# Attention of layer 0: four heads weighted by one burst of four column tiles, in every second turn

## The chip, the cores and the metric

The kernel runs on one core of one Trainium2 chip. The metric is the time of one execution on the device, in microseconds (us), and lower is better. The engines are called by the profile's names: PE is TensorE (PEld are its weight loads), DVE is VectorE, ACT is ScalarE, POOL is GpSimd, SP is the engine that starts the DMAs.

## The reference

Two transformer layers over eight sequences of 256 tokens and 512 features. The change lies in the attention of layer 0. It has 32 query heads of 16 features, and eight key and value heads, each of which serves four query heads:

```python
xq = (x @ Wq).reshape(b, s, N_HEADS, HEAD_DIM)       # 8 x 256 x 32 x 16
xk = (x @ Wk).reshape(b, s, N_KV_HEADS, HEAD_DIM)    # 8 x 256 x 8 x 16
xv = (x @ Wv).reshape(b, s, N_KV_HEADS, HEAD_DIM)
xk = jnp.repeat(xk, N_REP, axis=2)                   # N_REP = 4
xv = jnp.repeat(xv, N_REP, axis=2)
scores = jnp.einsum('bqhd,bkhd->bhqk', xq, xk) / math.sqrt(HEAD_DIM)   # causal mask
probs = jax.nn.softmax(scores.astype(jnp.float32), axis=-1)
out = jnp.einsum('bhqk,bkhd->bqhd', probs, xv).reshape(b, s, N_HEADS * HEAD_DIM)
return out @ Wo
```

After it come a residual and a layer norm, the feed-forward part of layer 0 (a 512 x 512 product and eight small experts whose weights are a sparsemax), another norm, and then the attention and the feed-forward part of layer 1, which the change does not touch.

## The kernel before

Layer 0 is one function, `layer0`, in which each engine has its own program; they meet only at semaphores. Tiles of layer 0 are named l_... in the profile, those of layer 1 a_... and f_....

A *batch* b is one sequence, 0 to 7. In a batch, PE, ACT and DVE go through 16 *turns* i, each for two heads (a pair); two turns in a row, an even one and an odd one, are the four heads that share one value head g = i // 2. The order of work is written out by hand in the function `batch` of each engine. The rest of the work, called *filler* here, is put between the steps of the turns by the same lists: the projections, rotations and stackings of the next batch (`heads`), and the output product, the norms and the feed-forward part of the batch before (`tails`). Batch 0 has no tails and batch 7 no heads. Batches 2 to 6 are one loop body on PE and DVE (`Fori(2, B - 1)`).

In turn i of PE stand, in this order:

- `turn` (L309, L310, L313): six transposes of the exponentials `p` of pair i into two PSUM banks. It waits for the exponentials (`exp_done`).
- filler, in some turns also `turn_group` (L338), which turns the finished output of four heads.
- `scores` for pair i + 2 (L301, L302). It writes the banks that the transposes of turn i used, so it waits until ACT (`pT0_done`, L629, 512 columns) and DVE (`pT1_done`, L842, 256 columns) have copied them to `pT`.
- `weigh` for pair i (L327, L330): the values `V` of the value head (32 columns, one of them ones for the sum) times `pT`. Head h of pair i writes the 32 PSUM partitions from 32 j, j = 2 (i % 2) + h, so that each head is a column tile of its own of PE's array, and four heads fill the bank `OB`. Both operands are fp32, and the trace shows two matmul records for each call.

`pT` has two buffers, one for even and one for odd pairs. ACT, in turn i: the copy of the four-head output `ot` when it is complete (`group`, L634), the copy L629 of pair i, then the four exponentials of pair i + 1 (L622), then filler. DVE, in turn i: mask and minimum of the scores of pair i + 1 (`mask_scores`, L835, four operations), the copy L842 of pair i, the division of the last four heads (`group`, L850, L852, signals `o_out`), then filler: rotations L800 to L802, norms, and in turn 10 `sparsemax` (L908 to L924). POOL stacks the rotated queries of the next batch (L132, L135, L137) and does other elementwise filler (L1103, L1108).

The semaphore `pv_done` counts weighed pairs. ACT and DVE wait for it before they overwrite a buffer of `pT`, ACT before it copies `ot`, and before it sets the next batch's `V`.

Of the kernel before, what the change touches and what calls it, by code (L numbers as in the profile page):

```python
# [32 lines left out]
def layer0(nc, xT_in, x_in_t, w_qkv, w_o, w_base, w_lr, w_lb, b_base_row, b_router_row, cos_t, sin_t, mask_t, ident_t,  # L33
# [4 lines left out]
    H, G, HD, E, R = 32, 8, 16, 8, 16  # L38
    HP, NP = HD // 2, H // 2
# [3 lines left out]
    with ExitStack() as ctx:  # L43
# [3 lines left out]
        def sem(name):  # L47
            return ctx.enter_context(nc.semaphore("l0_" + name))

        def pair(name, shape):  # L50
# [45 lines left out]
        exp_done, p_turned, pT0_done, pT1_done, pv_done, ot_done = (  # L96
            sem("exp_done"), sem("p_turned"), sem("pT0_done"), sem("pT1_done"), sem("pv_done"), sem("ot_done"))
        o_turned, rinv_done, o_out, oT_turned, oT_hi, oT_lo = (
            sem("o_turned"), sem("rinv_done"), sem("o_out"), sem("oT_turned"), sem("oT_hi"), sem("oT_lo"))
# [12 lines left out]
        def wait(eng, semaphore, value, total=None):  # L112

            if isinstance(value, int):
                if total is not None:
                    value = min(value, total)
                if value <= 0:
                    return
            eng.wait_ge(semaphore, value)
# [94 lines left out]
        def _(pe):  # L214
# [100 lines left out]

            def weigh(n, i):

                N, st, g = NP * n + i, i % 2, i // 2
                wait(pe, pT0_done, N + 1)
                wait(pe, pT1_done, N + 1)  # L320
                if i == 0:
                    wait(pe, v_set, n + 1)
                if i % 2 == 0:
                    wait(pe, o_out, G * n + g)
                for h in range(2):
                    j = 2 * (i % 2) + h
                    pe.matmul(bank[VC * j:VC * (j + 1), OB, 0:S], V[:, 0, g], pT[:, st, h * S:(h + 1) * S], start=True, stop=False)  # L327
                for h in range(2):
                    j = 2 * (i % 2) + h
                    mm = pe.matmul(bank[VC * j:VC * (j + 1), OB, P:S], V[:, 1, g], pT[:, st, 4 * P + h * P:4 * P + (h + 1) * P],  # L330
                                   start=False, stop=True)
                mm.then_inc(pv_done, 1)

            def turn_group(n, g):

# [89 lines left out]
            def batch(b, heads, tails):  # L425

                m, n, first = b - 1, b + 1, isinstance(b, int) and b == 0
                for i in range(NP):
# [92 lines left out]
                    if i == 12:  # L521
                        if heads:
                            turn_queries(n, 0, 1)
                    weigh(b, i)
                    if i == 0:
                        if tails:
# [1609 lines left out]
```

## Time and profile before

| | us |
|---|---|
| median of 3 runs | 2332.35 |
| lowest, highest | 2330.53, 2336.29 |
| the profiled execution, span from first to last instruction | 2333.2 |
| PE busy in it | 2210.4 (95%) |
| DVE, ACT, POOL busy in it | 1603.0, 1072.6, 795.9 |
| layer 0's turns in it: first `turn`, last `weigh` | 42.6 to 605 |

The span is the time of the profiled execution; the table has nothing else around it. A busy share says how long an engine had at least one instruction under way. It does not say what the engine was waiting for in the rest, nor whether a faster instruction would end anything sooner: for that the order of single instructions in a turn has to be read.

### The profile page before, as it was taken

To read this page: it belongs to the slowest core of one execution; us is meant where nothing else is said; L and a number is where in the kernel's file an instruction comes from. 1 tells how busy PE (TensorE), PEld (TensorE's weight loads), DVE (VectorE), ACT (ScalarE), POOL (GpSimd) and SP (SyncE) were. 2 spreads that over 40 slices of the span, in tenths; PEclk is the share of its full clock that TensorE was granted. 3 is DMA by queue.
4 is the path that set the end of the run, shared out by engine and by line. 5 is a ranking of instruction groups with operands and counts; after the bars stand their busy time and mean duration, and the time that the engine had idled before them with its cause. 6 is when DMAs were issued, how large, how long until landed. Compare 5 with 4: busy or idle time off the path is not lost. (4 is left out here: it accounts for less than half of the span.)

```text
span 2333.2 us, 45098 instructions
## 1 busy us (share of the span) xinstructions
PE 2210.4 (95%) x14400; PEld 1921.7 (82%) x14400; DVE 1603.0 (69%) x4994; ACT 1072.6 (46%) x2782; POOL 795.9 (34%) x621
## 2 busy tenths in 40 slices
PE   6899888988779999999999999999999999899998
PEld 4677666766579999999999999999999997788886
DVE  5577666767567777777777777777778886433336
ACT  3766656666334444444444444444444444222222
POOL 2444323431133443443443434434434333211011
PEclk8999989999889999999999999999999999999999
DMA  2100111012160000000000100000000000000001
GB/s 86 55 29 19 46 46 46 0 37 73 45 275 0 18 28 0 18 27 0 18 27 0 45 0 18 27 0 18 27 0 18 0 0 28 19 27 19 26 18 72
DMA packets 19868, 73.34 MB, mean 31 GB/s; under 512 B 2624, under 2 KB 3136, under 8 KB 17600
## 3 DMA queue, kind: packets, MB, share of 16 engines
q1 hardware_dynamic: 19776, 72.36, 8.8%
q8 instruction: 27, 0.44, 0.1%
q14 instruction: 65, 0.53, 0.1%
HBM read 55.57 MB, written 16.78 MB: 31 GB/s over the span
## 5 line engine op out<-in xcount | busy, mean ns | idle before, releaser
L1468 ACT ACTIVATE a_q_hi<-kept_rows 128x512 fp32r<-128x512 f32 x128 | 81.3, 635 | 403.2 <-POOL kept_rows L1270 401.1
L1455 ACT ACTIVATE kept_rows<-kept_rows,a_nmax 128x128 f32<-128x128 f32 (+1 forms) x512 | 227.0, 445 | 65.2 <-DVE a_nmax L1542 63.7
L26 PE MATMUL a_bank<-a_XT_hi,a_Wq_lo 128*128 (+1 forms) x896 | 253.6, 283 | 0.0
L24 PE MATMUL a_bank<-a_XT_hi,a_Wq_hi 128*128 (+1 forms) x896 | 253.6, 283 | 0.0
L25 PE MATMUL a_bank<-a_XT_lo,a_Wq_hi 128*128 (+1 forms) x896 | 253.6, 283 | 0.0
L1270 POOL TENSOR_TENSOR kept_rows<-kept_rows,a_tmp 128x512 f32<-128x512 f32 x127 | 164.5, 1295 | 191.4 <-DVE a_tmp L1562 191.4
L24 PE MATMUL a_bank<-a_Wo_hi,a_o_hi 128*128 128x512 f32 x512 | 205.5, 401 | 1.1 <-DVE a_o_lo L1520 1.1
L1668 POOL TENSOR_TENSOR a_k<-a_k,a_tmp 128x256 f32<-128x256 f32 x64 | 47.2, 738 | 452.2 <-DVE a_tmp L1562 452.2
L622 ACT ACTIVATE l_p<-l_p,l_nmax 128x256 f32<-128x256 f32 (+1 forms) x512 | 190.2, 447 | 22.9 <-DVE l_nmax L835 22.9
L26 PE MATMUL a_bank<-a_Wo_hi,a_o_lo 128*128 128x512 f32 x512 | 199.8, 390 | 0.0
L25 PE MATMUL a_bank<-a_Wo_lo,a_o_hi 128*128 128x512 f32 x512 | 199.5, 390 | 0.0
L1272 POOL TENSOR_TENSOR a_q_lo<-kept_rows,a_q_hi 128x512 fp32r<-128x512 f32 x127 | 164.8, 1297 | 94.6 <-ACT a_q_hi L1468 94.6
L835 DVE CUSTOM_DVE_ANT_0 l_p<-l_bank,kept_mask 128x256 f32<-128x256 f32 (+1 forms) x512 | 151.9, 353 | 38.6 <-issue 37.4
L1553 DVE TENSOR_SCALAR kept_rows<-kept_rows,a_rinv 128x128 f32<-128x128 f32 (+1 forms) x512 | 169.4, 389 | 4.5
L24 PEld LDWEIGHTS a_bank<-a_XT_hi,a_Wq_hi 128*128 128x128 f32 x896 | 172.0, 192 | 0.0
L25 PEld LDWEIGHTS a_bank<-a_XT_lo,a_Wq_hi 128*128 128x128 f32 x896 | 172.0, 192 | 0.0
L26 PEld LDWEIGHTS a_bank<-a_XT_hi,a_Wq_lo 128*128 128x128 f32 x896 | 172.0, 192 | 0.0
L1956 DVE TENSOR_TENSOR f_h_lo<-f_h,f_h_hi 128x512 fp32r<-128x512 f32 x64 | 47.2, 778 | 175.5 <-ACT f_h_hi L1875 175.3
L1520 DVE TENSOR_TENSOR a_o_lo<-a_bank,a_o_hi 128x512 fp32r<-128x512 f32 x128 | 88.2, 690 | 93.8 <-ACT a_o_hi L1443 83.0
L1542 DVE CUSTOM_DVE_ANT_0 kept_rows<-a_bank,kept_mask 128x128 f32<-128x128 f32 (+1 forms) x512 | 151.2, 351 | 0.6 <-PE a_bank L26 0.6
L1583 DVE TENSOR_TENSOR a_pT_lo<-a_bank,a_pT_hi 128x512 fp32r<-128x512 f32 x192 | 120.6, 683 | 26.8 <-ACT a_pT_hi L1475 26.8
L1561 DVE TENSOR_TENSOR a_tmp<-a_bank,kept_sin 64x512 f32<-64x512 f32 (+1 forms) x192 | 116.0, 604 | 2.6
(271 smaller groups left out, 6719.6 us busy)
## 6 DMA issues: line engine op xcount, KB each, us to landing
kept_stage<-w_attn SPq DMA_DIRECT2D x7, 1536.0 KB, 6.0
kept_stage<-w_attn SPq DMA_DIRECT2D x8, 1024.0 KB, 4.8
kept_raw<-w_ffn SPq DMA_DIRECT2D x8, 513.0 KB, 3.4
kept_rows<-xT SPq DMA_DIRECT2D x8, 512.0 KB, 5.7
l_X<-x SPq DMA_DIRECT2D x8, 512.0 KB, 4.0
x<-l_X SPq DMA_DIRECT2D x16, 256.0 KB, 2.0
x2T_hi<-kept_stage SPq DMA_DIRECT2D x8, 512.0 KB, 4.0
x2T_lo<-kept_stage SPq DMA_DIRECT2D x8, 512.0 KB, 5.2
```

The source lines that it names most:

```text
L24: pe.matmul(out, w[0], x[0], start=first, stop=False)
L25: pe.matmul(out, w[0], x[1], start=False, stop=False)
L26: return pe.matmul(out, w[1], x[0], start=False, stop=last)
L622: act.activation(t, t, ACT.Exp, bias=nmax[:, st, j:j + 1], scale=-1.0).then_inc(exp_done, 1)
L835: dve.tensor_tensor_reduce(t, src, msk, -SCALE, BIG, ALU.add, ALU.min, nmax[:, st, j:j + 1]).then_inc(masked, 1)
L1270: eng.tensor_tensor(q32[:, hs, :], q32[:, hs, :], tmp[:, hs, :], ALU.add).then_inc(q_rot, 1)
L1272: eng.tensor_tensor(q[1][:, hs, :], q32[:, hs, :], q[0][:, hs, :].bitcast(F32), ALU.subtract).then_inc(q_lo, 1)
L1455: act.activation(t, t, ACT.Exp, bias=nmax[:, j:j + 1], scale=-1.0, accum_out=rsum[:, j:j + 1]).then_inc(exp_done, 1)
L1542: dve.tensor_tensor_reduce(t, src, msk, -SCALE, BIG, ALU.add, ALU.min, nmax[:, j:j + 1]).then_inc(masked, 1)
L1553: dve.tensor_scalar(t, t, rinv[:, half * HG + h:half * HG + h + 1], None, ALU.mult).then_inc(p_ready, 1)
L1561: dve.tensor_tensor(tmp_t[0:64], src[64:128], s_lo, ALU.mult)
L1583: dve.tensor_tensor(pT[1][:, c], bank[:, S0 + i, :], pT[0][:, c].bitcast(F32), ALU.subtract).then_inc(pT_lo, 1)
```

## The change

`weigh` does nothing in an even turn. In an odd turn it weighs both pairs, so four heads in four column tiles: first the four matmuls of 256 columns, then the four of 128 columns. The waits move with it, and `pv_done` rises by 2 at once.

```diff
             def weigh(n, i):
 
-                N, st, g = NP * n + i, i % 2, i // 2
+                if i % 2 == 0:
+                    return
+                N, g = NP * n + i, i // 2
                 wait(pe, pT0_done, N + 1)
                 wait(pe, pT1_done, N + 1)
-                if i == 0:
+                if i == 1:
                     wait(pe, v_set, n + 1)
-                if i % 2 == 0:
-                    wait(pe, o_out, G * n + g)
-                for h in range(2):
-                    j = 2 * (i % 2) + h
+                wait(pe, o_out, G * n + g)
+                for j in range(4):
+                    st, h = j // 2, j % 2
                     pe.matmul(bank[VC * j:VC * (j + 1), OB, 0:S], V[:, 0, g], pT[:, st, h * S:(h + 1) * S], start=True, stop=False)
-                for h in range(2):
-                    j = 2 * (i % 2) + h
+                for j in range(4):
+                    st, h = j // 2, j % 2
                     mm = pe.matmul(bank[VC * j:VC * (j + 1), OB, P:S], V[:, 1, g], pT[:, st, 4 * P + h * P:4 * P + (h + 1) * P],
                                    start=False, stop=True)
-                mm.then_inc(pv_done, 1)
+                mm.then_inc(pv_done, 2)
```

Only PE's order changes. In an even turn of the loop body, turn 2, PE has before (rows of PE's instructions in program order, with the semaphores that each waits for):

```order
L301 MATMUL l_bank<-l_KZ,l_QT 128x512 [waits l0_pT1_done,l0_pT0_done]
L302 MATMUL l_bank<-l_KZ,l_QT 128x256
L327 MATMUL l_bank<-l_pT,l_V 32x256 [waits l0_o_out,l0_pT1_done,l0_pT0_done]
L327 MATMUL l_bank<-l_pT,l_V 32x256
L330 MATMUL l_bank<-l_pT,l_V 32x128 x2
L119 ISA
L309 MATMUL l_bank<-kept_ident,l_p 128x128 [waits l0_exp_done]
```

and now, at the same place:

```order
L301 MATMUL l_bank<-l_KZ,l_QT 128x512 [waits l0_pT1_done,l0_pT0_done]
L302 MATMUL l_bank<-l_KZ,l_QT 128x256
L119 ISA
L309 MATMUL l_bank<-kept_ident,l_p 128x128 [waits l0_exp_done]
L310 MATMUL l_bank<-kept_ident,l_p 128x128
```

The transposes of turn 3 now stand right behind the scores of pair 4, and the wait for `o_out` is gone from this place. In turn 3, an odd turn, PE has before:

```order
L302 MATMUL l_bank<-l_KZ,l_QT 128x256
L327 MATMUL l_bank<-l_pT,l_V 32x256 [waits l0_pT1_done,l0_pT0_done]
L327 MATMUL l_bank<-l_pT,l_V 32x256
L330 MATMUL l_bank<-l_pT,l_V 32x128 x2
L119 ISA
L309 MATMUL l_bank<-kept_ident,l_p 128x128 [waits l0_exp_done]
```

and now:

```order
L302 MATMUL l_bank<-l_KZ,l_QT 128x256
L328 MATMUL l_bank<-l_pT,l_V 32x256 [waits l0_o_out,l0_pT1_done,l0_pT0_done]
L328 MATMUL l_bank<-l_pT,l_V 32x256 x3
L331 MATMUL l_bank<-l_pT,l_V 32x128 x4
L119 ISA
L309 MATMUL l_bank<-kept_ident,l_p 128x128 [waits l0_exp_done]
```

The two pairs of matmuls of the even turn have joined the two of the odd turn, and `o_out` is waited for here. The lines L327 and L330 of before are L328 and L331 of the changed kernel.

## Rows read from the trace of the kernel before

**Rows 1.** Layer 0's turns: stretch, its length; PE, PEld, DVE, ACT, POOL busy; clock, DMA.
```profile
44.00:604.00 560.00, 506.64 (x3513) 377.49 (x3511) 381.32 (x1808) 361.04 (x871) 203.51 (x142) 0.95 0.11 37
```

**Rows 2.** Groups by line, 44 to 605 us, PE: busy, mean ns | idle before.
```profile
L327 PE MATMUL l_bank<-l_pT,l_V 128*32 128x256 f32 x512 | 84.2, 408 | 1.0 <-DVE l_Oat L852 1.0
...
L301 PE MATMUL l_bank<-l_KZ,l_QT 128*128 128x512 f32 x126 | 57.6, 457 | 41.5 <-DVE l_pT L842 36.7 <-ACT l_pT L629 4.3
```

**Rows 3.** Timeline, batch 4, turn 4 and the start of turn 5: start, length.
```profile
346.84 1.48 ACT L622 ACTIVATE l_p<-l_p,l_nmax 128x256 f32<-128x256 f32 x4
...
348.22 0.28 PE L302 MATMUL l_bank<-l_KZ,l_QT 128*128 128x256 f32 x1
348.43 0.63 PE L327 MATMUL l_bank<-l_pT,l_V 128*32 128x256 f32 x4
348.88 0.39 PE L330 MATMUL l_bank<-l_pT,l_V 128*32 128x128 f32 x4
349.20 0.33 PE L309 MATMUL l_bank<-kept_ident,l_p 128*128 128x128 f32 x1
```

**Rows 4.** Timeline, batch 4: an fp32 product on the whole array, and what follows.
```profile
366.48 2.12 PE L387 MATMUL l_bank<-l_Lr,l_x1T 128*128 128x136 f32 x16
368.35 0.48 PE L301 MATMUL l_bank<-l_KZ,l_QT 128*128 128x512 f32 x1
```

**Rows 5.** Timeline, batch 4, turn 2 to the scores of turn 3.
```profile
340.91 0.33 PE L309 MATMUL l_bank<-kept_ident,l_p 128*128 128x128 f32 x1
...
343.10 0.42 DVE L842 TENSOR_SCALAR l_pT<-l_bank 128x256 f32<-128x256 f32 x1
...
344.43 0.40 PE L301 MATMUL l_bank<-l_KZ,l_QT 128*128 128x512 f32 x1
```

**Rows 6.** Timeline, batch 4, turn 6 and the start of turn 7.
```profile
355.11 1.49 ACT L622 ACTIVATE l_p<-l_p,l_nmax 128x256 f32<-128x256 f32 x4
...
357.78 0.33 PE L309 MATMUL l_bank<-kept_ident,l_p 128*128 128x128 f32 x1
```

**Rows 7.** Timeline, batch 1, turn 0 and the start of turn 1.
```profile
105.91 1.49 ACT L622 ACTIVATE l_p<-l_p,l_nmax 128x256 f32<-128x256 f32 x4
...
107.97 0.27 PE L309 MATMUL l_bank<-kept_ident,l_p 128*128 128x128 f32 x1
```

**Rows 8.** Timeline, batch 4, turns 8 to 11, one engine each.
```profile
363.00 1.48 ACT L622 ACTIVATE l_p<-l_p,l_nmax 128x256 f32<-128x256 f32 x4
...
365.53 2.52 POOL L1103 TENSOR_TENSOR l_x1T_lo<-l_x1T,l_x1T_hi 128x512 fp32r<-128x512 f32 x2 [0.79 <-ACT l_x1T_hi L640]
...
373.07 2.41 POOL L137 TENSOR_TENSOR l_Qs<-kept_rows,l_Qs 128x1024 fp32r<-128x1024 f32 x1
...
373.27 2.24 DVE L914 TENSOR_TENSOR l_c<-l_c 128x16 f32<-128x16 f32 x1
...
379.19 0.68 PE L301 MATMUL l_bank<-l_KZ,l_QT 128*128 128x512 f32 x1 [1.25 <-DVE l_pT L842]
```

**Rows 9.** Timeline, batch 4, turn 13 and the start of turn 14.
```profile
387.51 0.28 DVE L835 CUSTOM_DVE_ANT_0 l_p<-l_bank,kept_mask 128x128 f32<-128x128 f32 x1
...
388.20 0.42 DVE L842 TENSOR_SCALAR l_pT<-l_bank 128x256 f32<-128x256 f32 x1 [0.39 <-PE l_bank L313]
388.48 1.49 ACT L622 ACTIVATE l_p<-l_p,l_nmax 128x256 f32<-128x256 f32 x4
...
390.06 0.33 PE L309 MATMUL l_bank<-kept_ident,l_p 128*128 128x128 f32 x1
```

**Rows 10.** Timeline, batch 4, turn 0.
```profile
329.18 0.42 PE L302 MATMUL l_bank<-l_KZ,l_QT 128*128 128x256 f32 x1
...
330.95 1.11 PE L352 MATMUL l_bank<-kept_ident,l_Oat 128*128 128x128 f32 x4
```

**Rows 11.** Stretches in turn 11 of batches 4 and 5, columns as in Rows 1.
```profile
379.28:382.69 3.41, 3.41 (x17) 2.11 (x17) 1.20 (x9) 1.89 (x5) 2.20 (x1) 0.50 0.00 0
455.00:458.00 3.00, 2.02 (x17) 1.40 (x18) 2.03 (x14) 2.89 (x8) 0.71 (x1) 1.00 0.00 0
```

## The prediction

> **What bounds the kernel now.** I first took the busy time of the stretch that holds layer 0's turns. PE is busy for 507 of 560 us, DVE for 381, ACT for 361, at a mean granted clock of 0.95 [rows 1]. So PE is the first suspect, but 53 us are idle, and the groups by line say where: most of it, 41.5 us, lies before the scores, L301, and DVE's copy L842 ended 36.7 us of that [rows 2]. A saving on PE is thus worth something only in turns where PE comes last. This has to be read turn by turn in the timeline, and I did so for every turn; batches 1 to 6 repeat one pattern, so one place of each kind stands in the rows.
>
> Turn 4 shows the kind where PE is last [rows 3]. ACT's four exponentials for pair 5 end at 346.84 + 1.48 = 348.32. The transposes that wait for them start at 349.20, because PE is still busy: the second score matmul starts at 348.22, the burst of `weigh` at 348.43. The transposes are 0.88 late, and behind them everything else of the turn.
>
> Turn 13 shows the other kind [rows 9]. The exponentials end at 388.48 + 1.49 = 389.97 and the transposes start at 390.06. So 0.09 to 0.10 behind ACT is as early as they can start.
>
> **What the change takes from an even turn.** From the second score matmul to the next transposes go 349.20 - 348.22 = 0.98 us [rows 3]. With the burst gone some time still lies between them: at most the 0.21 that L327 starts behind L302; I take 0.18, as no tile shape changes there any more. So PE gains 0.98 - 0.18 = **0.80 us in an even turn**, if nothing else holds it. Over 64 even turns this would be 51 us. The even turn's two heads must now fit elsewhere.
>
> **What it adds to an odd turn.** The four records of L327 start at 348.43 and L330 at 348.88: 0.45 us for four records of 256 columns [rows 3]. On the whole array an fp32 record of 136 columns takes (368.35 - 366.48) / 16 = 0.117 us, 0.86 ns a column [rows 4]. One after the other, four records of 256 columns would take 0.88. So the two column tiles already run side by side, at nearly twice the rate. No row shows four. The bounds: nothing, if four tiles run side by side as two do; and 0.45 + 0.22 = 0.67 us, if they run in pairs (0.22 is half of 0.45, for the 128 columns). I take nothing, because two tiles show no loss: 0.88 / 0.45 = 1.95.
>
> The Trainium skill, "TensorE: Matmul & The Clock Gate", section "Measured speedup vs the span model", gives a pack of tiles one matmul's time and about 4 ns for each further tile. By this the four heads cost 8 ns more than two, and the sum stays. The same table has 2.38 times for three column tiles, which speaks against it; that is a rival below.
>
> **The waits.** `pv_done` now comes for both pairs at the end of the odd turn. The copies of pair i + 2 to `pT` wait for it, but they also wait for the transposes of turn i + 2, which PE issues behind that burst. So no engine waits longer. The wait for `o_out` moves by a turn, and there only gets earlier than needed; before it cost PE 1.0 us, once [rows 2]. Scores of pair i + 2 waited for the same copies of pair i as `weigh`, so no wait for `pT` goes away.
>
> **How much of the 0.80 is left, turn by turn** (each is what DVE, ACT or PE, whichever is last, allows):
>
> - Turn 4: the exponentials allow 0.88 - 0.10 = **0.78** [rows 3].
> - Turn 6: exponentials end at 356.60, transposes start at 357.78, 1.18 later; all **0.80** [rows 6].
> - Turn 2: the transposes at 340.91 come 0.80 earlier, but the scores of turn 3, at 344.43, need DVE's copy, which ends at 343.52 and hangs on filler (a rotation), not on PE. A semaphore takes some 0.1, as behind the exponentials, so they could start 0.77 to 0.80 earlier; I take **0.77** [rows 5].
> - Turn 0, batches 1 and 2: exponentials end at 107.40, transposes start at 107.97; 0.57 - 0.10 = **0.47** [rows 7].
> - Turn 0, batches 3 to 6: ACT and DVE are late there at the head of the loop, PE has idled, and its clock is at the lower level. L302 to L352 takes 1.77 instead of 0.98 [rows 10]. Without the burst it is about 0.36, so 1.41 is saved at the low clock. If the low stretch then ends at the same moment, other work falls into it, and half of this is left. I take **0.70**, the lower end.
> - Turns 8 and 10: **nothing**. From turn 8's exponentials (363.00) a chain without a gap on POOL or DVE leads past both: ACT's copies of x1, POOL from 365.53 on, until L137 ends at 375.48; DVE's L914, a tiny operation that takes 2.24 us instead of some 0.2, ends just behind it at 375.51; then the masks, the copy L842, and at 379.19 the scores, for which PE has waited 1.25 us [rows 8]. Neither `weigh(8)` nor `weigh(10)` is in this chain. PE only waits longer.
> - Turn 12: the transposes of turn 13 come 0.80 earlier, but DVE's copy L842 can start only when the last mask L835 is done, at 387.79, so 0.39 to 0.41 earlier than its 388.20. The scores hang on it, and on them turn 14: **0.38** [rows 9].
> - Turn 14: the exponentials and DVE's norms pace this place; **nothing**.
>
> Batches 1 and 2: 0.47 + 0.77 + 0.78 + 0.80 + 0.38 = 3.20 each, 6.4 together. Batches 3 to 6: 0.70 instead of 0.47, 3.43 each, 13.7. Batches 0 and 7 have half the filler, and more of their turns look like turn 13; I give them half, 1.7 each, 3.4. Sum 23.5 us.
>
> **What is late next.** In turns 10 and 11 PE idles up to 1.6 us longer. In batch 4 its clock is 0.50 (1.2 GHz) for 3.41 us right behind that idle time, in batch 5 it stays 1.00 (2.4 GHz) [rows 11]. If batches 5 and 6 fall too, each loses up to half of 3.41, 1.7 us. I take off 1.5 in all. That leaves **22 us**: 2333.2 - 22 = 2311.2 for the profiled execution. The median of the runs is 0.85 below its span, so **2310.3 us**.
>
> **The rivals.**
>
> *Four tiles run only in pairs.* Then each burst of four is 0.67 longer. It costs this in the odd turns outside the chain of turns 8 to 11, six a batch: 8 x 6 x 0.67 = 32 us, against 22 saved: 2343 us, slower. For it: no row shows more than two tiles at once. Against it: two run at 1.95 times, with no loss. It decides once the burst is 22 / 48 = 0.46 us longer than before. Chance 0.09.
>
> *Four tiles share something.* If the rate of a tile falls a little as more run, the burst grows by a part of the 0.67. I take a quarter, 0.17 us; 48 bursts lose 8 us: 2318 us. For and against it stands the same as for the pairs. Chance 0.14. The Trainium skill's 2.38 times for three column tiles (same page and section) is 0.79 of three; kept for four, this would make the burst longer by about the same, an estimate from that page.
>
> *It is hidden.* The even turns' gain comes back as waits in more places than I found: for DVE, whose masks are back to back in turns 2 to 5, or as lower clock in all batches. Then 2326 to 2338, no change that can be told. For it: 36.7 us of PE's waits already are for DVE [rows 2]. Against it: turns 4 and 6, which have gaps on both other engines. Chance 0.10.
>
> *More is kept.* Turn 0 keeps 1.41 in batches 3 to 6 (2.8 more), batches 0 and 7 keep as much as the others (3), POOL's and DVE's collision falls shorter as the ops meet otherwise (up to 2.24 - 0.2, six times, 12). Together up to 18: about 2295. Chance 0.12.
>
> *My forecast*, 2304 to 2317: 0.55.
>
> **The numbers.** A difference below 0.3%, 7 us, can't be told from no change here. Forecast, shared loss and more kept are all below 2325: 0.55 + 0.14 + 0.12 = 0.81 faster; hidden 0.10 same; pairs 0.09 slower. The range 2298 to 2328 leaves out the pairs, part of the hidden, and the best of more kept.
>
> **What would show it.** In the profile after, the 512 records of 256 columns come in 64 bursts of eight; from the first of them to L331 it is 0.45 us, as before, and 0.5 to 0.9 in the rivals. In turn 4 the transposes start 0.10 behind the exponentials. In turn 3 the scores start 0.1 to 0.15 behind L842. From turn 8's exponentials to turn 11's scores it is still 16.2 us, and PE's idle time before the latter grows. POOL, DVE and ACT busy times stay. Layer 0's turns get 20 to 25 us shorter and layer 1 keeps its length. Wrong it would be if bursts grow, if the collision of L914 with POOL changes its length, or if the clock is low for more stretches than before.

## The result, and the profile after

| | before | after |
|---|---|---|
| runs, median (range), us | 2333.36 (2329.84 to 2336.29), 6 runs | 2311.7 (2307.7 to 2324.34), 6 runs |
| profiled execution, span, us | 2333.2 | 2307.1 |
| PE busy, us | 2210.4 | 2158.8 |
| DVE / ACT / POOL busy, us | 1603.0 / 1072.6 / 795.9 | 1601.4 / 1071.5 / 795.1 |

The ratio of the times is 0.9921 with a 95% interval of 0.9899 to 0.9943: **faster by 0.8%**, 13 to 24 us by the interval. The two medians lie 22 us apart. The 2310.3 us of the prediction lie 1.4 us from the median; for the profiled execution 2311.2 was forecast and 2307.1 measured. The runs after are spread more widely than those before (16.6 us against 6.5), and one of the experiments shows where the spread lies.

Four engines did the same work in the same number of instructions; only PE's busy time fell, by 51.6 us. That is close to the 51 us that the prediction named as the most that could come out of it, and less than half of it reached the end. The last turn of layer 0 starts at 577.05 instead of 602.42, 25.4 us earlier. Of this, 0.8 us lies ahead of the first turn, where the change does nothing, so the turns themselves are 24.6 us shorter; the part behind them kept its length within 0.8 us.

Lines from L327 on stand one lower after the change: L842 is now L843, L327 is L328, L622 is L623.

Layer 0's turns, as [rows 1]: the stretch, its length, busy time of PE, PEld, DVE, ACT and POOL, granted clock, DMA.

```profile
42.00:577.00 535.00, 455.45 (x3496) 353.62 (x3496) 378.61 (x1808) 359.57 (x870) 202.91 (x142) 0.95 0.11 38
```

PE's groups by line in this stretch, as [rows 2]:

```profile
L301 PE MATMUL l_bank<-l_KZ,l_QT 128*128 128x512 f32 x126 | 57.6, 457 | 47.6 <-DVE l_pT L843 42.7 <-ACT l_pT L630 4.9
L328 PE MATMUL l_bank<-l_pT,l_V 128*32 128x256 f32 x504 | 41.2, 399 | 0.0
```

PE is idle for about 80 of 535 us where it was for 53 of 560, and the wait of the scores for DVE's copy grew from 36.7 to 42.7 us. The burst's records are busy for 41.2 us in all instead of 84.2: the same records, but now eight at a time overlap. (The stretch holds 504 of the 512; the last burst lies behind it, at 578.73.)

The burst of four column tiles in the timeline (batch 4, turn 1; start, length, engine and line). It answers to the burst of two in [rows 3]:

```profile
320.81 0.28 PE L302 MATMUL l_bank<-l_KZ,l_QT 128*128 128x256 f32 x1
321.02 0.64 PE L328 MATMUL l_bank<-l_pT,l_V 128*32 128x256 f32 x8
321.47 0.40 PE L331 MATMUL l_bank<-l_pT,l_V 128*32 128x128 f32 x8
321.81 0.33 PE L309 MATMUL l_bank<-kept_ident,l_p 128*128 128x128 f32 x1
```

From L328 to L331 it is 0.45 us, for eight records as for four before; from L302 to the transposes 1.00 against 0.98. Two more heads cost 0.02 us.

Turns 4, 2 and the start of 5, where the prediction expected PE to be last, as [rows 3, 5]:

```profile
324.94 0.27 PE L309 MATMUL l_bank<-kept_ident,l_p 128*128 128x128 f32 x1
...
327.98 0.42 DVE L843 TENSOR_SCALAR l_pT<-l_bank 128x256 f32<-128x256 f32 x1
...
328.54 0.47 PE L301 MATMUL l_bank<-l_KZ,l_QT 128*128 128x512 f32 x1
...
331.03 1.49 ACT L623 ACTIVATE l_p<-l_p,l_nmax 128x256 f32<-128x256 f32 x4
...
332.40 0.28 PE L302 MATMUL l_bank<-l_KZ,l_QT 128*128 128x256 f32 x1
332.57 0.33 PE L309 MATMUL l_bank<-kept_ident,l_p 128*128 128x128 f32 x1
```

The exponentials of turn 4 end at 331.03 + 1.49 = 332.52 and the transposes start at 332.57, 0.05 behind them; it was 0.88. The turn lasts 2.72 us instead of 3.55. From L302 to L309, without a burst, it is 0.17. Turn 2 lasts 0.86 less, so the transposes of turn 3 come that much earlier. The scores of turn 3 then have to wait: they stand 0.14 behind DVE's copy (327.98 + 0.42 = 328.40), and turn 3 is 0.17 longer. Half of this is the wait (the scores start 3.60 behind the transposes instead of 3.52). The first score matmul behind the wait also takes 0.47 instead of 0.40.

The chain past turns 8 to 11, as [rows 8], with rows of ACT, POOL, DVE and PE:

```profile
345.86 1.48 ACT L623 ACTIVATE l_p<-l_p,l_nmax 128x256 f32<-128x256 f32 x4
...
348.38 2.51 POOL L1104 TENSOR_TENSOR l_x1T_lo<-l_x1T,l_x1T_hi 128x512 fp32r<-128x512 f32 x2 [0.77 <-ACT l_x1T_hi L641]
...
349.33 2.12 PE L388 MATMUL l_bank<-l_Lr,l_x1T 128*128 128x136 f32 x16 [0.28 <-ACT l_x1T L641]
...
350.84 1.29 POOL L1109 TENSOR_TENSOR l_X<-l_X,l_b_base 128x512 f32<-128x512 f32 x1
...
351.49 0.17 DVE L895 TENSOR_TENSOR l_z<-l_bank,l_b_router 128x16 f32<-128x16 f32 x1 [1.87 <-PE l_bank L388]
...
354.54 1.29 POOL L135 TENSOR_TENSOR kept_rows<-kept_rows 128x512 f32<-128x512 f32 x1
...
354.71 1.17 DVE L913 TENSOR_TENSOR l_c<-l_c 128x16 f32<-128x16 f32 x1
...
355.91 0.17 DVE L914 TENSOR_TENSOR l_c<-l_c 128x16 f32<-128x16 f32 x1
...
355.92 2.42 POOL L137 TENSOR_TENSOR l_Qs<-kept_rows,l_Qs 128x1024 fp32r<-128x1024 f32 x1
356.12 2.26 DVE L915 TENSOR_TENSOR l_c<-l_c 128x16 f32<-128x16 f32 x1
...
362.06 0.47 PE L301 MATMUL l_bank<-l_KZ,l_QT 128*128 128x512 f32 x1 [1.25 <-DVE l_pT L843]
```

From the exponentials to the scores of turn 11 it is 362.06 - 345.86 = 16.20 us; it was 16.19. Turn 8 became 0.86 shorter and turn 9 0.87 longer: there PE's L388 now waits for ACT's copies of x1 (L641). Turn 10 became 0.87 shorter, and in batches 5 and 6, where PE had the full clock before and after, turn 11 became 0.85 longer.

### The profile page after: what moved, and what is told of

Its sections match the earlier page's. It is cut to its first block and busy times, and to the rows that moved or that the text cites. A ratio compares the mean times of both kernels' runs of the same rounds, so it can differ in the third digit from the quotient of the medians.

```text
span 2307.1 us, 45029 instructions
## 1 busy us (share of the span) xinstructions
PE 2158.8 (94%) x14400; PEld 1898.1 (82%) x14400; DVE 1601.4 (69%) x4994; ACT 1071.5 (46%) x2782; POOL 795.1 (34%) x621
## 5 line engine op out<-in xcount | busy, mean ns | idle before, releaser
L623 ACT ACTIVATE l_p<-l_p,l_nmax 128x256 f32<-128x256 f32 (+1 forms) x512 | 190.4, 450 | 34.8 <-DVE l_nmax L836 34.8
L1864 ACT ACTIVATE f_h<-f_bank,f_b 128x512 f32<-128x512 f32 x64 | 43.2, 685 | 161.0 <-PE f_bank L26 148.0
```

What stands on the lines that cost most here:

```text
L623: act.activation(t, t, ACT.Exp, bias=nmax[:, st, j:j + 1], scale=-1.0).then_inc(exp_done, 1)
```

## The experiments

The kernel before was run beside each of them on the same chip; ratios are against it. A turn's length is from the first transpose L309 of one turn to that of the next.

**Only half of the weighting.** Heads (2, 3) alone are weighed in odd turns, but for the first turns of batch 0.

```
-                for j in range(4):
+                heads_now = range(4) if isinstance(n, int) and n == 0 and g == 0 else (2, 3)
+                for j in heads_now:
```

> The even turn weighs nothing and the odd turn weighs only its own two heads, as in the kernel before (the first four heads of the first batch alone are all weighed). It leaves out half of the weighting, so its time is a bound and no version of the kernel. If four column tiles run side by side at no cost (my theory), this is no faster than the changed kernel: 2308 to 2316 us, and the time from the first 256-column record of a burst to the first 128-column one is 0.45 us in both. If the four tiles share something, it is faster than the changed kernel by 48 bursts times what they lose; 8 us or more would be a quarter of what two tiles side by side gain.

This kernel leaves out half of the weighting, so its time is only a bound. Measured: 2316.41 us (2308.85 to 2318.76, 6 runs), ratio 0.9921 [0.9904, 0.9939]. That is the changed kernel's own ratio, 0.9921 as well. Leaving the two heads out gains nothing that could be told over weighing them beside the others. The intervals are some 4 us wide to each side, so the finer answer comes from the profile: in batches 1 to 6, turns 5 and 7 are 0.01 to 0.03 us shorter here than in the changed kernel.

**The same eight records, pair by pair.** The order in the program is that of the rival: both passes of heads 0 and 1, then those of 2 and 3.

```
+                for st in range(2):
+                    for h in range(2):
+                        j = 2 * st + h
                         pe.matmul(... V[:, 0, g] ...)
+                    for h in range(2):
+                        j = 2 * st + h
                         mm = pe.matmul(... V[:, 1, g] ...)
```

> As the changed kernel, but in the odd turn the four heads are weighed as two bursts of two column tiles, one behind the other. My theory: the odd turn's burst is 0.67 us longer than in the changed kernel, six odd turns a batch feel it, 8 x 6 x 0.67 = 32 us: about 2343, slower than the kernel before by some 10. The rival that the gain comes from a wait that was moved (for o_out, or the pT copies) and not from tiles that run together: as fast as the changed kernel, about 2312.

Measured: 2312.52 us (2309.85 to 2315.71, 4 runs), ratio 0.9911 [0.9895, 0.9927]. My expectation was wrong: I had taken it that an order in pairs makes PE run in pairs. The timeline shows that it doesn't (same place as above):

```profile
320.33 0.28 PE L302 MATMUL l_bank<-l_KZ,l_QT 128*128 128x256 f32 x1
320.54 0.65 PE L329 MATMUL l_bank<-l_pT,l_V 128*32 128x256 f32 x8
321.00 0.41 PE L332 MATMUL l_bank<-l_pT,l_V 128*32 128x128 f32 x8
321.34 0.33 PE L309 MATMUL l_bank<-kept_ident,l_p 128*128 128x128 f32 x1
```

All eight records of 256 columns stand in 0.65 us, and those of 128 columns in a group behind them, though the program has four of the latter in between. So in the trace the second pair doesn't wait for the first pair's last records. This kernel didn't test the price of the rival. Nor does it part column tiles that run together from the other rival in the expectation, a gain from the moved waits, since both give this time. Another was needed.

**The four heads in two column tiles.** The order is as in the last one, but the second pair writes into the first two column tiles again (part of the output is lost, from the second four heads on). The matmuls of 128 columns change in the same way.

```
+                first = isinstance(n, int) and n == 0 and g == 0
                 for st in range(2):
                     for h in range(2):
+                        place = 2 * st + h if first else h
-                        pe.matmul(bank[VC * j:VC * (j + 1), ...
+                        pe.matmul(bank[VC * place:VC * (place + 1), ...
```

> The eight calls of the odd turn, but all four heads in the column tiles of the first two (the third and fourth head overwrite them; the first four heads of the first batch alone go to four tiles). So part of the output is lost, and PE does the same number of matmuls in two column tiles instead of four. If tiles of their own are what makes the third and fourth head free (my theory after the run with two bursts behind each other), the odd turn's burst is 0.6 to 0.7 us longer than in the changed kernel and the time is 2335 to 2345 us. If fp32 matmuls of 32 columns would overlap in one tile too, it is 2312 us.

Measured: 2339.58 us (2337.09 to 2341.85), ratio 1.0039 [1.0025, 1.0052]: some 9 us slower than before. Against the kernels with four tiles it is 21 to 30 us slower, by their ratios (0.9948 to 0.9911). Its burst:

```profile
333.27 0.28 PE L302 MATMUL l_bank<-l_KZ,l_QT 128*128 128x256 f32 x1
333.48 0.62 PE L330 MATMUL l_bank<-l_pT,l_V 128*32 128x256 f32 x4
333.93 0.39 PE L333 MATMUL l_bank<-l_pT,l_V 128*32 128x128 f32 x4
334.15 0.60 PE L330 MATMUL l_bank<-l_pT,l_V 128*32 128x256 f32 x4
334.58 0.39 PE L333 MATMUL l_bank<-l_pT,l_V 128*32 128x128 f32 x4
334.90 0.33 PE L309 MATMUL l_bank<-kept_ident,l_p 128*128 128x128 f32 x1
```

The second pair starts 334.15 - 333.48 = 0.67 us behind the first. This is the rival's world, with the 0.67 that it had named and a time near its 2343 us. By the profile seven odd turns a batch pay for it, turn 9 too, and not the six of the rival's sum; only turn 11 is free. The waits are those of the changed kernel, so the moved waits alone give no gain. What decides is whether the four heads have a column tile each. One thing the run doesn't part: the second pair also writes the same PSUM columns as the first.

**The change in turns 2, 4 and 6 alone, and in 8 and 10 alone.** Both kernels have the same code with another set of groups:

```
+                four = g in (1, 2, 3)
+                if four and i % 2 == 0:
+                    return
...
+                heads_now = range(4) if four else (2 * (i % 2), 2 * (i % 2) + 1)
```

The second has `four = g in (4, 5)`.

> Only value heads 1, 2 and 3 (turns 2 to 7) are weighed in bursts of four; all other turns are as before. My reading of the turns: 0.77 + 0.78 + 0.80 = 2.35 us a batch in turns 2, 4 and 6, less 0.17 that comes back in turn 3 and 0.32 in turn 7 by the profile after, so 1.9 to 2.3 us a batch in seven batches, 13 to 16 us: 2317 to 2320. The rival that every even turn gives the same: 3 of 8 of 22 us, 8 us: 2325.

> Only value heads 4 and 5 (turns 8 to 11) are weighed in bursts of four; all other turns are as before. My reading: the chain from turn 8's exponentials over POOL and DVE to turn 11's scores hides both, so no gain in batches 1 to 6 and at most 1 or 2 us from batches 0 and 7: 2330 to 2334. If PE idles long enough for its clock to fall in more batches, up to 3 us slower. The rival that every even turn gives the same: 2 of 8 of 22 us, 5.5 us: 2328, and in the profile turn 11's scores come 0.9 to 1.7 us earlier after turn 8's start.

Measured: turns 2, 4 and 6 give 2319.95 us (2315.31 to 2321.98), inside the 2317 to 2320 expected. The ratio is 0.9948 [0.9934, 0.9962], 12 us, which can't be told from the 13 to 16. Turns 8 and 10 give 2333.77 us (2328.87 to 2337.67, 11 runs), ratio 1.0006 [0.9996, 1.0016], nothing. In its profile turns 8 and 10 are 0.83 to 0.88 shorter in batches 1 to 6 and turn 9 is 0.85 to 0.88 longer. Turn 11 is longer by 0.83 in batch 6, where the turns around it kept their length. So the waits of turns 9 and 11 take all that PE saves there.

**Loosening the chain.** POOL adds up the next batch's queries (L137) at the same time as DVE's tiny operations run. Here POOL waits until DVE is done with them:

```
                             if tails:
+                                wait(pool, hw_done, m + 1)
```

It stands ahead of `stack_queries(n, 1)`. The same edit was made in the changed kernel and in the kernel before.

> The changed kernel, and in turn 11 POOL starts to stack the queries only when DVE's sparsemax of that batch is done. If my reading of the chain of turns 8 to 11 is right (two tiny operations of DVE stand behind POOL's large ones), L912 and L914 take 0.2 instead of 1.2 and 2.2 us, turn 11's scores come 2.5 to 3 us earlier in six batches, and PE's clock falls in fewer of them: 2292 to 2300 us. If the chain only seems to bind there (rival: turn 11 is held by PE's own filler or by late queries in turn 12), 2308 to 2314 us.

> The kernel before with the same later start of POOL. There PE's filler ends only 0.4 us before sparsemax, so less is won: 1.5 to 2 us a batch, 9 to 12 us, 2321 to 2325 us. Together with the run of the changed kernel this says what the change is worth when the chain no longer hides turns 8 and 10: 26 to 30 us instead of 21. If the chain does not hide them, both kernels gain the same.

Measured: 2287.5 us (2287.29 to 2290.03) on the change, ratio 0.9818 [0.9805, 0.9831], and 2313.36 us (2312.85 to 2316.75) on the kernel before, 0.9928 [0.9915, 0.9942]. Both gained more than expected. Turn 11 became 2.1 to 2.3 us shorter in batches 5 and 6 of the kernel before, for the 1.5 to 2 expected. In batches 1 to 4 it became 2.9 to 3.1 us shorter and turn 12 by another 0.6 to 0.8, down to the 5.25 us that it takes in batches 5 and 6. DVE, POOL and PE in batch 4, with the edit on the change:

```profile
341.94 0.18 DVE L913 TENSOR_TENSOR l_c<-l_c 128x16 f32<-128x16 f32 x1
342.37 0.18 DVE L915 TENSOR_TENSOR l_c<-l_c 128x16 f32<-128x16 f32 x1
344.56 2.39 POOL L132 TENSOR_TENSOR l_Qs<-kept_rows 128x1024 fp32r<-128x1024 f32 x1 [5.21 <-DVE l_z L925]
346.23 0.47 PE L301 MATMUL l_bank<-l_KZ,l_QT 128*128 128x512 f32 x1
```

L913 and L915 take 0.18 us each instead of 1.17 and 2.26, and turn 11 lasts 3.50 us instead of 6.57. So POOL was the cause of these lengths. The change is worth 2313.36 - 2287.5 = 26 us with the chain loosened. Between the profiles of these two kernels turn 10's 0.83 to 0.88 now stays in batches 1 to 6 (turn 11 differs by at most 0.04). Turn 8's 0.83 to 0.87 is still taken back in turn 9 (0.84 to 0.88 longer), as the wait for ACT's copies of x1 is as before. The collision hid turn 10, and not turn 8.

**The loops over the batches written out.** In turn 0 of batches 3 to 6 PE is idle; here it is in the changed kernel, batch 4, with one row of DVE:

```profile
304.86 0.54 PE L268 MATMUL l_bank<-l_ident_r,l_Qs 128*128 128x128 f32 x4
306.83 0.44 PE L339 MATMUL l_bank<-kept_ident,l_ot 128*128 128x128 f32 x2 [1.43 <-ACT l_ot L635]
...
313.45 0.06 DVE L829 MEMSET l_gate<- 128x1 f32 x1 [8.26 <-issue]
...
315.17 0.77 PE L301 MATMUL l_bank<-l_KZ,l_QT 128*128 128x512 f32 x1 [6.08 <-DVE l_pT L843]
315.73 0.41 PE L302 MATMUL l_bank<-l_KZ,l_QT 128*128 128x256 f32 x1
316.33 1.09 PE L353 MATMUL l_bank<-kept_ident,l_Oat 128*128 128x128 f32 x4 [0.19 <-DVE l_KZ L821]
```

PE waits 6.08 us for DVE's copy, and DVE itself had issued nothing for 8.26 us, without waiting for anything that the profile shows. From L302 to L353 it is 0.60 us where it was 1.77 [rows 10].

The edit, on top of the last one, on PE, ACT and DVE:

```
-            with pe.Fori(2, B - 1) as b:
+            for b in range(2, B - 1):
-            with act.Fori(2, B - 2) as b:
+            for b in range(2, B - 2):
-            with dve.Fori(2, B - 1) as b:
+            for b in range(2, B - 1):
```

> The changed kernel with POOL's later start, and the loops over batches of PE, ACT and DVE written out, so that no engine jumps back at the head of batches 3 to 6. Turn 0 of those batches took 11.0 to 13.1 us in the profile of the changed kernel against 4.2 in the others. If the jump is the cause, they take 4.2 as well, 33 us less in all: 2260 to 2270 us, the fastest of all versions. If something else of the batch's start is the cause (the stores of x, the load of the next x), 2292 to 2300 us as without it.

> The kernel before with POOL's later start and the loops over batches written out, so the pair of the fastest version so far (2248.1), without the change. If the change is worth in every batch what its turns give (turns 0, 2, 4, 6, 8, 10, 12, with what comes back in 3, 7, 9, 13), this is 24 to 28 us above it: 2272 to 2276 us. If a part of its gain came only from turn 0 behind the loop's jump (at the low clock), it is less: 20 us or below, 2268.

Measured: 2248.12 us (2247.45 to 2248.76), ratio 0.9646 [0.9633, 0.9659], on the change, and 2273.8 us (2271.68 to 2276.39), 0.9742 [0.9728, 0.9755], on the kernel before. The same place with the loops written out:

```profile
281.18 0.54 PE L268 MATMUL l_bank<-l_ident_r,l_Qs 128*128 128x128 f32 x4
281.56 0.41 PE L339 MATMUL l_bank<-kept_ident,l_ot 128*128 128x128 f32 x2
...
283.56 0.40 PE L301 MATMUL l_bank<-l_KZ,l_QT 128*128 128x512 f32 x1
```

From L268 to the scores it is 2.38 us instead of 10.31. Turn 0 takes 4.20 us in batches 1 to 6. In the changed kernel with its loops, batch 2, the first pass of the loop, has 4.20 as well, so it is the jump back that costs, and not the loop's form of the instructions. The three loops were written out together: which engine's jump counts is not shown.

The first kernel is faster than the 2260 to 2270 us expected and the fastest of the study, 3.5% below before. The second lies inside its 2272 to 2276. The two medians differ by 25.7 us, but the kernel before ran 5 us slower beside the second (2334.63) than beside the first (2329.53). By the two ratios the change is worth some 22 us, with an uncertainty of 4 to 5. The profiles say it more finely: each of batches 1 to 6 is 3.82 to 3.86 us shorter with the change (60.37 for 64.23 in batch 4), 23.1 in all, and batches 0 and 7 come on top. So the 24 to 28 expected is in keeping with the turns and not settled by the times.

**The changed kernel once more.** It ran without any edit, to see where its spread comes from.

> The changed kernel once more, unchanged, for its spread: its first six runs went from 2307.7 to 2324.3, those of the kernel before from 2329.8 to 2336.3. If the spread comes from PE's clock, which in some batches falls in the longer idle time of turns 9 to 12, the runs with a lower mean clock are the longer ones (0.967 to 0.977 for 2324 to 2308), and the median stays between 2309 and 2316 us.

Measured: 2320.32 us (2315.91 to 2323.95), ratio 0.9948 [0.9935, 0.9962], outside the 2309 to 2316 expected: 14 us below the kernel before beside it, and not 22. The ratio is that of the kernel with turns 2, 4 and 6 alone, so the times by themselves don't show that the other turns give anything here. The eleven runs of this kernel have a median of 2318.06, and the mean granted clock goes with the time: 2307.7 us has 0.977, 2324.34 has 0.967. The windows view of 433 to 440 us, first of the profiled execution above, then of this one (columns as before), and this one's burst:

```profile
433.00:440.00 7.00, 4.42 (x36) 3.09 (x36) 4.78 (x27) 4.89 (x12) 2.40 (x1) 1.00 0.00 1
```

```profile
433.00:440.00 7.00, 4.46 (x27) 2.98 (x28) 3.92 (x25) 3.62 (x9) 2.36 (x1) 0.67 0.00 1
```

```profile
435.98 0.76 PE L301 MATMUL l_bank<-l_KZ,l_QT 128*128 128x512 f32 x1 [1.26 <-DVE l_pT L843]
...
436.88 1.08 PE L328 MATMUL l_bank<-l_pT,l_V 128*32 128x256 f32 x8
```

It is batch 5, the end of turn 11 and turn 12, where PE comes out of the idle time behind the chain (the two executions are shifted by some 0.5 us against each other). In one execution the granted clock stays at 1.00 (2.4 GHz), in the other it falls towards 0.50 (1.2 GHz), and the burst's records take 1.08 instead of 0.64. Turns 11 and 12 are 1.10 and 1.77 us longer there, 2.9 together, and 2.8 more in batch 6.

## Why the prediction was right, and where its terms were off

**Four column tiles side by side: right.** The prediction took 0.45 us from the first pass to the second, because two tiles ran at 1.95 times. It is 0.45 or 0.46 in 61 of the 64 bursts; the other three (0.53, 0.80, 0.86) have a granted clock of 0.50 to 0.92. Before the change ten of 128 bursts were longer (0.49 to 0.86) at such clocks too, so this is no mark of a rival. The two rivals on the burst (in pairs 0.67 more, shared a quarter of that) both fall: the first is what the two-tile kernel shows. The second puts 0.17 more on the whole burst, so 1.15 us from L302 to the transposes, where the rows show 1.00. The rule of the Trainium skill, "TensorE: Matmul & The Clock Gate", section "Measured speedup vs the span model", that a further tile costs about 4 ns, held here within 0.02 us for two more heads. No run has three column tiles, as its 2.38 times has. Eight records of 256 columns one after the other would take 1.76 us, an estimate from the 0.86 ns a column [rows 4], and the four tiles took 0.45, so 3.9 times.

**No longer waits in `weigh`: right.** The burst's group has 0.0 us idle before it, where it had 1.0 [rows 2], and PE isn't idle before the last burst, at 578.73, either.

**0.80 us in an even turn: up to 0.07 too small.** The gap from L302 to L309 that is left is 0.11 to 0.17, not 0.18, and the transposes can follow the exponentials by 0.05, not 0.10. Turn 4 gave 0.83 for 0.78, of which turn 5 took back 0.03.

**Turns 2 and 6.** Turn 2 gave 0.86, of which turn 3 took back 0.17, so 0.70 is left of the 0.77 in the sum. Turn 6 gave 0.87 [rows 6], but here a step was missed: turn 7 became 0.33 longer. PE turns the next batch's keys there, and waits for an ACT copy of the queries that hangs on no burst. The timeline of batch 4, turn 7, after:

```profile
340.59 0.60 ACT L608 ACTIVATE l_QT<-l_bank 128x512 fp32r<-128x512 f32 x1 [0.60 <-PE l_bank L268]
341.24 0.53 PE L288 MATMUL l_bank<-l_ident_r,kept_early 128*128 128x128 f32 x4
```

L288 starts 0.05 behind the end of L608. So turn 6 keeps 0.54, not 0.80. I had looked whether the transposes of turn 6 could come earlier and stopped there; the turn behind it has a wait of its own. Turns 2, 4 and 6 together kept 0.70 + 0.80 + 0.54 = 2.0 us in each of batches 1 to 6, not 2.35, which fits the 12 us that the kernel with these alone gained.

**Turns 8 and 10 nothing: right,** by the chain's 16.20 us and by the kernel with these alone. But it is two waits and not one: ACT's copies of x1 hold turn 9, and the collision of POOL and DVE holds turn 11.

**Turn 12.** It gave 0.87 to 0.89 in batches 5 and 6, and turn 13 took back 0.42: 0.45 left for the 0.38 predicted. The reason was as said: the masks end first. Turn 13 after:

```profile
368.85 0.29 DVE L836 CUSTOM_DVE_ANT_0 l_p<-l_bank,kept_mask 128x128 f32<-128x128 f32 x1
369.06 0.42 DVE L843 TENSOR_SCALAR l_pT<-l_bank 128x256 f32<-128x256 f32 x1
...
369.62 0.47 PE L301 MATMUL l_bank<-l_KZ,l_QT 128*128 128x512 f32 x1 [0.48 <-DVE l_pT L843]
```

DVE's copy stands right behind the last mask, and PE waits 0.48 us for it; before, it was the copy that waited, 0.39 us for PE's L313 [rows 9].

**Turn 0.** 0.52 and 0.61 us in batches 1 and 2 for the 0.47 [rows 7]. In batches 3 to 6 the turn became shorter by 1.18, 0.75, 0.28 and 1.39, 3.6 in all for the 2.8 (4 x 0.70), but turn 1 gave 1.7 of it back, as the next paragraph tells. The prediction had set half of 1.41 for low-clock work that falls in; the four values lie on both sides. The 1.41 was itself too large: from L302 to L353 0.60 us are left and not 0.36, with a wait of 0.19 for DVE's cast L821 in it, so 1.17 was saved.

**The clock: the right mechanism, the wrong place and size.** I had taken off 1.5 us for turn 11 of batches 5 and 6. In the profiled execution these kept the full clock. Instead, turn 1 of batches 5 and 6 was slow, 1.71 and 1.17 us longer than before, while turn 1 of batches 3 and 4, slow before, was 0.67 and 0.48 shorter: 1.7 us lost in the four. Batch 5, turn 1, before and after, in the windows view:

```profile
410.07:413.71 3.64, 3.64 (x29) 2.68 (x27) 1.44 (x3) 2.94 (x7) 0.00 (x0) 1.00 0.00 0
```

```profile
390.65:396.00 5.35, 5.35 (x36) 4.15 (x35) 1.77 (x7) 3.16 (x7) 0.00 (x0) 0.66 0.00 0
```

It took 5.35 us for 3.64, and batch 5 gained only 1.1 us in all. Batch 4 had the luck of the other side: before, PE ran at 0.50 in its turn 11 [rows 11]; after, it didn't, and turn 11 became 0.06 shorter and turn 12 1.47 shorter, where batch 5 has 0.85 longer and 0.89 shorter. That is 1.5 us of batch 4's 5.3. In the execution of the repeated run turns 11 and 12 fell as predicted, at 2.9 us a batch and not the "up to 1.7". What I called one cost is a draw in each execution, and the wide spread after goes with it. The forecast's 22 us is met by the medians of the six runs; the five later runs gave 14, and the median of all eleven, 2318.06, lies just above the 2304 to 2317 that the forecast had given the greatest chance. So the agreement to 1.4 us is in part luck. The range held all eleven.

**The sum.** The eight batches changed by -2.8, -2.9, -3.0, -4.3, -5.3, -1.1, -2.8 and -2.3: 24.6 us in this execution, where 23.5 less 1.5 was predicted. The misses partly cancel: turns 6 and 2 gave less, turns 4, 12 and 0, and batches 0 and 7 (5.2 for the 3.4 predicted), gave more. Batches 1 and 2 gave 2.9 and 3.0 for 3.20.

What stays open is why some executions fall to the lower clock at one place and others at another. No run here tells.

## What to carry to other kernels

Work of PE that uses a part of the array belongs beside other work that uses the rest, and the order in the program matters less than that each piece has tiles of its own. What such a saving is worth has to be read turn by turn, also in the turn behind the one that gets shorter, since a wait there can take it back in full. And where a hidden chain stands, its own cause is often worth more than the change: here the collision of two engines and the heads of the loops held 61 us (2334.63 to 2273.8), against the change's 14 to 22.

## What the runs showed of the hardware

- **Four column tiles of fp32 records run at the time of two.** 0.45 us from the first pass to the second with two or with four. It is the same when the program puts both passes of one pair ahead of those of the other: the trace still has all eight records of the first pass together. Two pairs in the same tiles follow each other, 0.67 us apart.
- **A large POOL operation holds up some tiny DVE ones until it ends.** L915 on 128x16 takes 2.26 us beside POOL's L137 (2.42 us) and 0.18 when POOL waits; its end, 358.38, stands 0.04 behind POOL's. L913 ends 0.05 behind L135 in the same way. Not every DVE operation is held: L895, also on 128x16 but with one input in PSUM (`l_bank`), takes 0.17 beside POOL's L1109. L914 started as L137 did and took 0.17. Which property decides was not tried apart.
- **The head of the loops costs far more than its instructions.** Turn 0 is 11.0 to 13.1 us in batches 3 to 6 and 4.2 with the loops written out. What in the jump takes the time, and on which engine, was not tried apart.
- **The granted clock after an idle time differs from execution to execution at the same place,** 0.67 or 1.00 over the same 7 us, for 2.8 to 2.9 us a batch.
